# Graph attention layer on one core: GpSimd weights four score tiles in even blocks and two in odd ones

**Profiler page.** How to read it: one execution, slowest core, us unless ns; L and a number is a source line. 1 busy time by engine, 2 the same in 40 slices (tenths; PEclk the granted TensorE clock), 3 DMA queues, 4 the chain that set the end, 5 groups by cost and what they waited for, 6 DMA issues and landing times.

```text
span 4344.9 us, 98318 instructions
## 1 busy us (share of the span) xinstructions
PE 4105.4 (94%) x31056; PEld 1351.9 (31%) x31056; DVE 3686.3 (85%) x3587; ACT 2704.9 (62%) x4805; POOL 3842.9 (88%) x2217
## 2 busy tenths in 40 slices
PE   8987999999999999999999999999999999999996
PEld 5642223222222232222232322222322322222322
DVE  5658898888888888888888898888988888889882
ACT  3324666666666666666666666666666666666664
POOL 1005999999999999999999999999999999999997
PEclk9987999999999999999999999999999999999998
DMA  6785333543345333443336333543346333453310
GB/s 212 239 244 88 62 66 75 102 81 66 60 90 101 70 66 75 93 91 59 63 82 115 67 66 71 98 90 57 60 86 109 72 61 69 99 86 66 61 42 24
DMA packets 1442777, 378.57 MB, mean 87 GB/s; under 512 B 1275216, under 2 KB 1415632, under 8 KB 1442256
## 3 DMA queue, kind: packets, MB, share of 16 engines
q1 hardware_dynamic: 1442256, 372.09, 41.6%
HBM read 286.39 MB, written 67.63 MB: 81 GB/s over the span
## 4 chain that ended last, share of the span: by engine, by line
PE 54%; POOL 25%; issue 12%; DVE 5%; ACT 2%; SPq 1%; DMA 1%; POOLq 0%; ACTq 0%; DVEq 0%
PE ps L654 22%; POOL pw L934 15%; PE ps L591 13%; PE ps L575 10%; POOL pw L938 8%; PE ps L533 5%; DVE mpart L819 3%; PE ps L607 3%; ACT pw L718 1%; POOL attnT L946 1%; DVE adjT L813 1%; DVE pw L804 1%; PE ps L524 1%; ACT ps L713 1%; SPq L346 0%
## 5 line engine op out<-in xcount | busy, mean ns | idle before, releaser
L934 POOL TENSOR_TENSOR pw<-pw,adjT 128x1024 f32<-128x1024 f32 x1024 | 2436.4, 2379 | 427.9 <-ACT pw L718 426.5
L819 DVE TENSOR_REDUCE mpart<-ps 128x4 f32<-128x2048 f32 x1024 | 2341.8, 2287 | 342.1 <-PE ps L575 338.0
L718 ACT ACTIVATE pw<-ps 128x512 f32<-128x512 f32 x3072 | 1711.3, 596 | 1260.8 <-PE ps L591 1253.9
L654 PE MATMUL ps<-pw,vmain 128*33 128x512 f32 x8192 | 1981.0, 602 | 29.9 <-POOL pw L934 23.4
L938 POOL TENSOR_TENSOR pw<-pw,adjT 128x512 f32<-128x512 f32 x1024 | 1322.8, 1292 | 45.5 <-ACT pw L718 45.5
L591 PE MATMUL ps<-qst,kmain 98*64 98x512 f16 x8192 | 1298.1, 391 | 36.0 <-issue 19.4
L575 PE MATMUL ps<-knat,qnat 32*128 32x512 f16 x12288 | 868.3, 386 | 115.5 <-DVE mpart L819 113.9
L591 PEld LDWEIGHTS ps<-qst,kmain 98*64 98x64 f16 x8192 | 398.0, 109 | 1209.6 <-issue 760.6
L804 DVE TENSOR_TENSOR pw<-ps,adjT 128x512 f32<-128x512 f32 x1024 | 698.7, 682 | 68.3 <-ACT ps L713 54.6
L654 PEld LDWEIGHTS ps<-pw,vmain 128*33 128x33 f32 x8192 | 456.6, 112 | 928.4 <-issue 446.0
L713 ACT ACTIVATE ps<-ps 128x512 f32<-128x512 f32 x1024 | 606.8, 593 | 98.2 <-PE ps L591 98.2
(11 more groups left out here) (39 smaller groups left out, 713.3 us busy)
## 6 DMA issues: line engine op xcount, KB each, us to landing
adj_nat<-in_adj SPq DMA_DIRECT2D x2048, 64.0 KB, 2.4
qk_parts<-adjT SPq DMA_DIRECT2D x128, 256.0 KB, 2.6
qst<-qk_parts SPq DMA_DIRECT2D x192, 128.0 KB, 2.9
kmain<-qk_parts SPq DMA_DIRECT2D x48, 512.0 KB, 9.1
adjT<-in_x SPq DMA_DIRECT2D x32, 512.0 KB, 4.4
v_rows<-adjT SPq DMA_DIRECT2D x32, 512.0 KB, 3.2
knat<-qk_parts SPq DMA_DIRECT2D x32, 512.0 KB, 3.7
qnat<-qk_parts SPq DMA_DIRECT2D x128, 128.0 KB, 2.7
```

What stands on the lines that cost most here:

```text
L654: mm = nc.tensor.matmul(pvd[h * 64:h * 64 + VW, :], vmain[:, g, 2 * w + x // 2, 2 * s + h, :], pw[:, i % RB, x, :], start=(w == 0 and x < ...
L718: nc.scalar.activation(pw[:, i % RB, x, :], bank, ACT.Exp, scale=SCALE).then_inc(exp_b, 1)
L819: nc.vector.tensor_reduce(mpart[:, k % 2, :, t, kc], banks, AX_X, ALU.max).then_inc(max_red, 1)
L934: nc.gpsimd.tensor_tensor(slot[:, 0:2], slot[:, 0:2], adjT[:, c % 2, 2 * w, :].unsqueeze(1).to_broadcast([P, 2, QC]), ALU.mult).then_inc(m ...
```

**Timings so far.**

| | before |
|---|---|
| time, median of 3 runs | 4334.27 us |
| profiled execution: its time / its span | 4346.71 / 4344.9 us |
| busy TensorE, VectorE, ScalarE, GpSimd | 94%, 85%, 62%, 88% |
| the chain that ended last: TensorE, GpSimd, issue, VectorE | 54%, 25%, 12%, 5% |

**Reference program.**

```python
# x: (8, 2048, 256) f32, adj: (8, 2048, 2048) f32, Wq, Wk, Wv, Wo: (256, 256), bo: (256,)
q, k, v = split_heads(x @ Wq.T), split_heads(x @ Wk.T), split_heads(x @ Wv.T)   # 8 heads of 32
scores = einsum('bhqd,bhkd->bhqk', q, k) / sqrt(32) + log(adj + 1e-06)[:, None]
out = einsum('bhqk,bhkd->bhqd', softmax(scores), v)
y = x + (merge_heads(out) @ Wo.T + bo)
result = (y - mean(y)) / sqrt(var(y) + 1e-5)          # over the features
```

**Patch.** Blocks are taken in pairs. In even blocks GpSimd weights all four tiles with one instruction, in odd blocks tiles 0 and 1 with one instruction; VectorE weights tiles 2 and 3 of odd blocks. TensorE's order is written per pair: an even block holds four tiles of its own and one of the odd block after it, an odd block the other three, and the place of the maxima group moves. VectorE reduces the maxima group ahead of turning the adjacency. The turn of the row maxima goes from TensorE to VectorE (one 128x32 float16 transpose), and their load is four transfers in place of two. Bias is added to x in the projection phase by GpSimd into a staging tile, stored to device memory (`xb_rows`, 512 KB a chunk), and that is what the residual load reads later; the add in the attention phase is gone. The diff, cut to its core:

```diff
+def on_vector(i, x):
+    return i % 2 == 1 and x >= 2
+
+
+def exp_place(i, x):
+
+    return 6 - x if i % 2 else x + 1
+
+
...
+def score_items(i, order, last):
+    return [] if last and i >= NBLK else [("s", i, x) for x in order]
+
+
 def block_items(i, first, last):
 
     j, u = divmod(i, 2 * NW)
-    tiles = [] if last and i + LB >= NBLK else [("s", i + LB, x) for x in range(4)]
-    max_t = [("max_t", j + 1)] if has_max_t(j, u, last) else []
-    return (tiles[:2] + max_t + [("max",)] + tiles[2:3] + extra_items(j, u, first, last) + tiles[3:] + [("pvd",)])
+    extra = extra_items(j, u, first, last)
+    if i % 2 == 0:
+        return (score_items(i + LB, (0, 1), last) + [("max",)] + score_items(i + LB, (2,), last) + extra
+                + score_items(i + LB, (3,), last) + score_items(i + LB + 1, (2,), last) + [("pvd",)])
+    return ([("max",)] + score_items(i + LB, (1,), last) + extra + score_items(i + LB, (0, 3), last) + [("pvd",)])
...
-    return [("max_t", 0)] + [("s", i, x) for i in range(LB) for x in range(4)]
+    return score_items(0, (0, 1, 2, 3), False) + score_items(1, (2, 1, 0, 3), False)
...
-        mrow = sb("mrow", [4 * QT, 2, P], F16)
+        mparts = sb("mparts", [P, 2, 4 * QT], F16)
+        mrow = sb("mrow", [P, 32], F16)
...
+        xb_st = pw[:, 0:2, :, :].rearrange("p s x q -> p (s x q)")[:, 0:2 * W].rearrange("p (s t d) -> p s t d", s=2, t=QT)
...
                 sp.wait_ge(maxt_cp, NPASS * b + j + 1)
-                for r in range(2):
-                    sp.dma_start(qst[KROWS + r:KROWS + r + 1, j % 2], mrow[:, r, :]
-                                 ).then_inc(mrow_in[j % 2], 16)
+                for i in range(4):
+                    sp.dma_start(qst[KROWS:SROWS, j % 2].rearrange("r h (t q) -> r (h t) q", t=QT)[:, :, i * 32:(i + 1) * 32],
+                                 mrow[i * 32:(i + 1) * 32, :]).then_inc(mrow_in[j % 2], 16)
...
-                        sp.wait_ge(xT_ps, DT * (n + 1))
+                        sp.wait_ge(xb_done, n + 1)
...
+                    sp.wait_ge(xb_done, n + 1)
+                    sp.dma_start(xb_rows[chunk_rows(n), :].rearrange("(t p) d -> p t d", p=P), xb_st[:, s]
+                                 ).then_inc(xb_stored[s], 16)
...
-                            sp.dma_start(y[:, :, :], x_rows[chunk_rows(NC * b + c), :]
+                            sp.dma_start(y[:, :, :], xb_rows[chunk_rows(NC * b + c), :]
...
-                mm.then_inc(st_a if x == 3 else st_b, 1)
+                mm.then_inc(st_a if on_vector(i, x) else st_b, 1)
...
-                    pe.wait_ge(m_ready, NPASS * b + k + 1)
-                    nc.tensor.transpose(bank[0:4 * QT, 0:P], m16[:, :], ident[:, :]).then_inc(maxt_mm, 1)
...
-                                    pe.wait_ge(mul_b, LEAD + 2 * V + 1)
-                                if x == 2:
-                                    pe.wait_ge(mul_b, LEAD + 2 * V + 2)
-                                    pe.wait_ge(mul_a, LEAD + V + 1)
+                                    pe.wait_ge(mul_b, LEAD + V + 1)
+                                if x == 2 and i % 2 == 1:
+                                    pe.wait_ge(mul_a, LEAD + NBLK * b + i + 1)
...
+            def turn_maxima(b, k):
+
+                J = NPASS * b + k
+                dve.wait_ge(m_ready, J + 1)
+                nc.vector.scalar_tensor_tensor(mparts[:, 0, :], m16[:, :], -2.0, m16[:, :], ALU.mult, ALU.add
+                                               ).then_inc(mhi, 1)
+                dve.wait_ge(mhi, J + 1)
+                nc.vector.scalar_tensor_tensor(mparts[:, 1, :], m16[:, :], -1.0, mparts[:, 0, :],
+                                               ALU.mult, ALU.subtract).then_inc(mlo, 1)
+                dve.wait_ge(mlo, J + 1)
+                if not isinstance(b, int) or b > 0 or k > 0:
+                    dve.wait_ge(mrow_in[(k - 1) % 2], 64 * (NPASS // 2 * b + (k - 1) // 2 + 1))
+                nc.vector.transpose(mrow[:, :], mparts[:, :, :].rearrange("p r n -> p (r n)")).then_inc(maxt_cp, 1)
 
             def reciprocal_out(b, j, s):
                 J = NPASS * b + j
...
                         turn_adj(b, *kt)
-                    if unit:
-                        max_out(b, *unit, mx_ps)
-                    if not (last and i + LB >= NBLK):
-                        weights_a(b, i + LB, ps[:, banks[("s", i + LB, 3)], :])
+                    a, x = (i + LB + 1, 2) if i % 2 == 0 else (i + LB, 3)
+                    if not (last and a >= NBLK):
+                        weights_a(b, a, x, ps[:, banks[("s", a, x)], :])
...
-                pool.wait_ge(exp_b, 3 * V + 2)
-                nc.gpsimd.tensor_tensor(slot[:, 0:2], slot[:, 0:2],
-                                        adjT[:, c % 2, 2 * w, :].unsqueeze(1).to_broadcast([P, 2, QC]), ALU.mult
-                                        ).then_inc(mul_b, 1)
-                pool.wait_ge(exp_b, 3 * V + 3)
-                nc.gpsimd.tensor_tensor(slot[:, 2], slot[:, 2], adjT[:, c % 2, 2 * w + 1, :], ALU.mult
-                                        ).then_inc(mul_b, 1)
+                if i % 2 == 0:
+                    pool.wait_ge(exp_b, 6 * half + 4)
+                    both = slot.rearrange("p (k h) q -> p k h q", k=2)
+                    nc.gpsimd.tensor_tensor(both, both, adjT[:, c % 2, 2 * w:2 * w + 2, :].unsqueeze(2)
+                                            .to_broadcast([P, 2, 2, QC]), ALU.mult).then_inc(mul_b, 1)
+                else:
+                    pool.wait_ge(exp_b, 6 * half + 6)
+                    nc.gpsimd.tensor_tensor(slot[:, 0:2], slot[:, 0:2],
+                                            adjT[:, c % 2, 2 * w, :].unsqueeze(1).to_broadcast([P, 2, QC]), ALU.mult
+                                            ).then_inc(mul_b, 1)
...
-            def add_bias(b, c):
-                pool.wait_ge(xres_in, 16 * (NC * b + c + 1))
-                nc.gpsimd.tensor_tensor(y[:, :, :], y[:, :, :],
-                                        bo_b[:, :].unsqueeze(1).to_broadcast([P, QT, D]), ALU.add
-                                        ).then_inc(xb_done, 1)
+            def add_bias(b, last):
+                for c in range(NC):
+                    n, s = b * NC + c, c % 2
+                    pool.wait_ge(x_ready[s], 16 * (b * (NC // 2) + c // 2 + 1))
+                    pool.wait_ge(xT_ps, DT * (n + 1))
+                    pool.wait_ge(xb_stored[s], LEAD + 16 * (b * (NC // 2) + c // 2))
+                    nc.gpsimd.tensor_tensor(xb_st[:, s], x_in[:, s],
+                                            bo_b[:, :].unsqueeze(1).to_broadcast([P, QT, D]), ALU.add
+                                            ).then_inc(xb_done, 1)
...
+            batches(pool, add_bias)
```

More of the change, by code:

```diff
@@ L151, in ring_before @@
 def ring_before(first):
-    held = [("s", LB - 1, x) for x in range(4 - RING, 4)]
+    held = score_items(1, (1, 0, 3), False)
     if first:
@@ L172, in attention_layer @@
         v_rows = nc.dram_tensor("v_rows", [B * N, D], F32, kind="Internal").ap()
+        xb_rows = nc.dram_tensor("xb_rows", [B * N, D], F32, kind="Internal").ap()
         rscr = nc.dram_tensor("rscr", [2, 2, QC], F32, kind="Internal").ap()
@@ L252, in attention_layer @@
         max_mm = sem("max_mm"); max_red = sem("max_red")
-        m_ready = sem("m_ready"); maxt_mm = sem("maxt_mm"); mhi = sem("mhi"); maxt_cp = sem("maxt_cp")
+        m_ready = sem("m_ready"); mhi = sem("mhi"); mlo = sem("mlo"); maxt_cp = sem("maxt_cp")
         eps_done = sem("eps_done"); adjt_cp = sem("adjt_cp")
         proj_mm = sem("proj_mm"); y_done = sem("y_done")
-        xb_done = sem("xb_done")
+        xb_done = sem("xb_done"); xb_stored = [sem("xb_stored0"), sem("xb_stored1")]
         st_done = sem("st_done"); mv_one = sem("mv_one"); mv_two = sem("mv_two"); var_done = sem("var_done")
@@ L287, in consumed @@
                 i, x = k, item[2]
[L288 to L292, removed]
+                half = NBLK // 2 * b + i // 2
+                if on_vector(i, x):
+                    return mul_a, LEAD + 2 * half + x - 1
+                return exp_b, 6 * half + exp_place(i, x)
             return y_done, LEAD + (NC * b + k) * QT + item[2] + 1
@@ L297, in _ @@
         def _(sp):
-            for done in (*hi_stored, *lo_stored, *v_stored, out_done, *raw_in, *rscr_in, *rden_in):
+            for done in (*hi_stored, *lo_stored, *v_stored, *xb_stored, out_done, *raw_in, *rscr_in, *rden_in):
                 sp.sem_inc(done, LEAD)
@@ L403, in _ @@
                 sp.wait_ge(v_stored[s], LEAD + 16 * B * NC // 2)
+                sp.wait_ge(xb_stored[s], LEAD + 16 * B * NC // 2)
             for piece in range(2, KT // 2 + 2):
@@ L505, in _ @@
         def _(pe):
-            for done in (v_ps, maxt_mm):
+            for done in (v_ps,):
                 pe.sem_inc(done, LEAD)
@@ L584, in score @@
                 if s == 0 and w == 0 and x == 0:
-                    pe.wait_ge(mrow_in[j % 2], 32 * (NPASS // 2 * b + j // 2 + 1))
```

(44 more changed lines are left out.)

**Forecast.** GpSimd was taken to bound the attention phase, TensorE close behind, with all three engines near 3.4 us after the change. 4334 - 150 (GpSimd relief) + 5 (projection stores) = about 4190 us, range 4105 to 4275.

**Effect.** Slower: a run takes 8.8% more time than it did.

The changed kernel takes 4717.8 us (median of 4 runs, 4716.0 to 4719.15) against 4337.52 us before (4 runs, 4331.3 to 4341.21). The ratio is 1.0878, 95% interval 1.0859 to 1.0897: 380 us slower. Forecast were 4190 us, in a range of 4105 to 4275.

The account below looks back on a forecast made before the run.

Parts of the forecast that it names:

- the turn of the maxima is once in 16 blocks and small: Attention phase: the changed turn of the row maxima comes once in 16 blocks and was called small, with no time charged.
- GpSimd sets the pace: Attention phase: GpSimd begins a block every 3.54 us undisturbed, TensorE close behind at 3.46 us.
- 4.46 us for four tiles and 2.31 us for two: GpSimd's two instructions per pair of blocks: 6.77 against 7.08 us, 0.155 us a block, 159 us over 1024 blocks.
- waits on ring banks: Attention phase: part of TensorE's 3.46 us repeat is waiting for ring banks, which the new order changes; no separate size.
- expected 150 us: Attention phase: about 60% credited of the 236 us that would go were GpSimd alone the limit.
- relief in all 1024 blocks: Attention phase: GpSimd saves 0.155 us a block, 159 us over 1024 blocks, before the 60% credit.
- The projection phase: Extra 512 KB store per chunk meets a DMA share of 0.65 in the first 520 us; charged 5 us.
- The way to the other side: Attention phase: long GpSimd instruction and held ring banks cost TensorE 0.35 us a block, about 4400 us; slower 0.10.

Follow-up runs that it names:

- run 25: Not a run label: in "Over the whole run 25 of the 32 chunks", 25 counts chunks of the kernel before whose last operation took 2.2 us.

**Why the prediction was wrong.**

**The main cause.** The step that failed is the sentence that "the turn of the maxima is once in 16 blocks and small". Ahead of that turn VectorE splits the 16 row maxima of a pass (16 blocks) into two float16 parts, with two instructions. Before the change the split read the turned maxima from PSUM; since the change both operands of each of its instructions come from SBUF (the first instruction reads the same tile twice), and in these runs such an instruction did not get done while GpSimd was working on its SBUF tiles. The first needs 0.16 us, and took 4.31 us on average; with the second one, which needs 0.17 us and took 1.19, that is 5.5 us a pass. In the trace of the changed kernel 63 of the 64 first instructions end 0.03 us behind the end of a GpSimd instruction; the other one ran ahead of GpSimd's first block and took 0.16 us. VectorE takes its instructions in order, so the reduction of a maxima group behind the split waits, and TensorE waits for the reduction's banks. With the old turn and its two transfers put back and all else of the change kept, the kernel took 4247.68 us in place of 4717.8. With the turn left on VectorE and only the 16 maxima placed in PSUM, so that one operand of the split comes from there, it took 4263.48 us and each instruction of the split 0.17 us, beside a running GpSimd instruction each time. With the new turn alone on the kernel before it took 4832.82 us. The cost has two parts, by the block times (from the start of one maxima reduction to that of the next) with and without the new turn: the block with the split lost 5.34 us (9.51 against 4.17), 342 us over 64 passes, and the two blocks behind it 2.05 us, 131 us in all. In the stretch examined TensorE came back at a granted clock of 0.50 after its idle time; that the clock makes up the whole of these 131 us is not shown.

The Trainium skill has this on the page "SBUF — State Buffer", section "Who interferes with whom": a VectorE instruction with two SBUF inputs contends with a GpSimd instruction that reads SBUF, and the order of issue decides which of the two is blocked. The trace agrees: 5.75 us for a split beside running GpSimd instructions, 0.17 us with one operand in PSUM.

**The trace before had the sign.** Of the small layer norm operations on VectorE, all 128x4, the last one of a chunk took 1.70 us on average and the first one 0.57 us, those between them 0.15 to 0.16 us. Groups of the kernel before, 2000 to 2500 us (busy us, mean ns):

```profile
L868 DVE TENSOR_TENSOR mv<-mv 128x4 f32<-128x4 f32 x4 | 6.8, 1703 | 0.1
...
L860 DVE TENSOR_TENSOR mv<-stats 128x4 f32<-128x4 f32 x4 | 0.6, 155 | 0.0
```

The timeline before the change shows the same picture: the operation stands beside GpSimd's instruction, and TensorE waits 2.98 us for the reduction behind it. The short ones that read two operands ran in the 0.38 us in which GpSimd waited. Over the whole run 25 of the 32 chunks had this last operation at 2.2 us.

```profile
2158.96 2.36 POOL L934 TENSOR_TENSOR pw<-pw,adjT 128x1024 f32<-128x1024 f32 x1 [0.38 <-ACT pw L718]
2159.14 2.20 DVE L868 TENSOR_TENSOR mv<-mv 128x4 f32<-128x4 f32 x1
...
2164.20 1.47 PE L575 MATMUL ps<-knat,qnat 32*128 32x512 f16 x12 [2.98 <-DVE mpart L819]
```

The prediction took the new instructions by their size and left these rows out.

**GpSimd sets the pace: wrong for ordinary blocks.** The sizes were right: forecast were 4.46 us for four tiles and 2.31 us for two, from start to start, and with the old turn put back they are 4.49 and 2.32 us where GpSimd does not wait. But GpSimd's time was the slower of the two that the prediction compared, and the blocks did not keep to it. Before the change GpSimd's two instructions, back to back, repeat every 3.55 us, 7.09 us for two blocks, and an ordinary pair of blocks (2 to 4 of a pass) took 6.97 us: GpSimd fell behind there and made it up elsewhere. With GpSimd relieved the pair takes 6.93 us, the same within 0.6%. With the old order and the new turn alone it takes 6.96 us, and GpSimd is again back to back in these blocks. In the pair order it is TensorE's own work: with the reduction cut from 2.29 to 1.23 us the pair stayed at 6.92 us, and four more matmuls a block made it 7.36 us. The prediction took part of TensorE's 3.46 us for waits on ring banks; in ordinary blocks of the pair order that does not hold. In the old order TensorE and the maxima loop (2.29 us reduction, then 0.83 us of matmuls and the two handovers) both come to 3.46 us, and no run separates them.

**What of the expected 150 us came.** 89 us, seen with the old turn put back, and they are a net. Steps that got shorter come to 2.4 us a pass, about 156 us. The largest is the step at the end of a chunk, 7.46 to 5.40 us, 2.06 us over 32 chunks or 66 us; there the layer norm operation that had waited now takes 0.16 us in all 32 chunks, since GpSimd stands idle beside it each time (by the start times in the trace):

```profile
L892 DVE TENSOR_TENSOR mv<-mv x32: 161/164/165, 559.9 to 4238.7; 128x4 f32<-128x4 f32 x32
```

Next are the step of the turn (4.62 to 4.17 us, 29 us) and the step from block 1 to 2 (3.98 to 3.59 us, 25 us). Against that some steps grew: blocks 4 to 6 from 6.91 to 7.12 us, 8 to 10 from 6.99 to 7.33, 13 to 14 from 4.06 to 4.47, together 0.96 us a pass or 61 us. With the old order and the new turn alone these three stay at 6.89, 6.93 and 4.06 us while the chunk end takes 5.36, so the growth came with the new order and its longer GpSimd instruction; which part of them makes it was not tested. The prediction had counted relief in all 1024 blocks; it was to be had in a few per pass. Without the split's wait the time would have stood inside the forecast range, at 4247.68 us, but in part by luck: the relief did not come where the prediction had put it.

**The projection phase.** Charged with 5 us for the extra stores; the first attention block (by its maxima reduction) begins at 382.1 us in place of 376.8. Right.

**The way to the other side.** Named were the long GpSimd instruction and the ring's banks, 0.35 us a block, with 4400 us. The kernel was slower, but not by that way: with both of them in place and the old turn it takes 4247.68 us, faster than before. Its price does not add up either: 0.35 us on TensorE's 3.46 us is 3.81 us and not 3.9, and 0.35 us in each of 1024 blocks would be 358 us, 4690 us in all.

**What to carry to other kernels.**

Look for tiny VectorE instructions with long durations before adding more of their kind: the profile counts a blocked instruction as busy, so the wait appears in no list of waits. Beside a GpSimd that is kept full, give a VectorE instruction at most one operand from SBUF; the first instruction of the split, rewritten to read the maxima from PSUM, took 0.17 us in place of 4.3. (The runs show it for float32 operations of 128x16 and 128x4.) And before crediting the relief of a busy engine to every block, compare the period of ordinary blocks with that of the steps at pass and chunk ends: here nearly all that was gained came from the latter.

**What the runs showed of the hardware.**

- A blocked VectorE instruction is not always served at the next boundary between two GpSimd instructions. With the new turn alone on the kernel before, where GpSimd works back to back, one wait lasted through five of its instructions (9.58 us, median 9.08 us over 64). In the changed kernel, with its four-tile instruction, 31 splits did get in at the first boundary (2.4 to 3.8 us), and the second instruction of the split was then held for 2.26 us by the next GpSimd instruction.
- In these two kernels the wait went with the work that GpSimd had in hand and not with the length of its instructions. In the changed kernel GpSimd had at most two instructions (4.54 and 2.36 us) left to do and held the split for 4.31 us on average; in the other, with shorter ones (2.36 and 1.27 us) but five or six of them left, for 9.06 us. In both, the split was through once GpSimd had run out of tiles. No run varies the two by themselves.
- After idling 5.75 us, TensorE needed 3.62 us for eight matmuls that take 1.89 us at the full clock; the granted clock of that stretch was 0.50.
